# Layer 1's context keys made in an earlier stage, rotary partners by shuffles, and layer 3's self attention reordered

**Trace summary.** One profiled execution on the slowest core, in us unless ns is written; L12 is line 12 of the kernel. 1 busy time (PEld: TensorE's weight loads), 2 busy tenths in 40 slices (PEclk: granted clock), 3 DMA queues, 4 the chain that ended last, 5 costly groups with the idle time before them and its releaser, 6 DMA issues. The chain is left out here.

```text
span 2708.2 us, 49313 instructions
## 1 busy us (share of the span) xinstructions
PE 2336.9 (86%) x18650; PEld 1839.1 (68%) x18657; DVE 1315.9 (49%) x2823; ACT 908.5 (34%) x1585; POOL 659.4 (24%) x1024
## 2 busy tenths in 40 slices
PE   8879999668899899899979997976987779499992
PEld 4647777434588655799958885744866668399992
DVE  3556666676457531112147763654135777611114
ACT  2133333564245311011122223531325667222223
POOL 1722222240223200122211111211321332133332
PEclk9889999889999899999989997987997999799996
DMA  7400000100020000588810003012630000289994
GB/s 282 169 1 1 0 0 1 32 1 0 24 65 2 32 0 0 189 313 310 312 53 0 0 0 94 2 50 63 173 82 4 2 2 3 94 273 325 325 327 144
DMA packets 163418, 254.06 MB, mean 94 GB/s; under 512 B 17600, under 2 KB 124224, under 8 KB 163008
## 3 DMA queue, kind: packets, MB, share of 16 engines
q1 hardware_dynamic: 154048, 230.89, 24.8%
q0 software_dynamic: 9216, 21.06, 2.9%
HBM read 220.26 MB, written 31.13 MB: 93 GB/s over the span
## 5 line engine op out<-in xcount | busy, mean ns | idle before, releaser
L3470 PE MATMUL te_pU<-te_xsT,te_wu 128*128 128x128 f32 x1952 | 236.0, 278 | 1.5 <-DVE te_xsT L3550 1.5
L3470 PEld LDWEIGHTS te_pU<-te_xsT,te_wu 128*128 128x128 f32 x1952 | 233.5, 195 | 5.3 <-issue 2.3
L3491 PE MATMUL te_pY<-te_wd,te_hT 128*128 128x256 f32 x976 | 220.8, 379 | 0.0
L3491 PEld LDWEIGHTS te_pY<-te_wd,te_hT 128*128 128x128 f32 x976 | 180.7, 190 | 22.0
L1236 PE MATMUL x_pB<-early,x_xlT 128*128 128x384 f32 x384 | 137.2, 502 | 4.6 <-DVE x_qn L1463 3.0
L3511 ACT ACTIVATE te_hT<-te_pU 128x512 f32<-128x512 f32 x78 | 46.6, 597 | 243.0 <-PE te_pU L3470 243.0
L2505 DVE TENSOR_REDUCE x_mx<-x_pR 128x8 f32<-128x1024 f32 x64 | 78.5, 1226 | 81.8 <-PE x_pR L2226 81.8
L3509 ACT ACTIVATE te_sg<-te_pG 128x512 f32<-128x512 f32 x44 | 26.3, 597 | 250.4 <-PE te_pG L3470 250.4
L3529 DVE COPY te_ys<-te_pY 128x256 f32<-128x256 f32 x61 | 25.9, 425 | 162.8 <-PE te_pY L3491 162.8
L1236 PEld LDWEIGHTS x_pB<-early,x_xlT 128*128 128x128 f32 x384 | 70.9, 195 | 47.6 <-issue 5.4
L3524 DVE TENSOR_TENSOR te_hT<-te_pU,te_sg 128x512 f32<-128x512 f32 x44 | 30.4, 692 | 149.7 <-ACT te_sg L3509 149.7
(11 more groups left out here) (661 smaller groups left out, 5672.8 us busy)
## 6 DMA issues: line engine op xcount, KB each, us to landing
te_wu<-in_L_ffn_w_upT SPq DMA_DIRECT2D x39, 1024.0 KB, 5.6
te_wd<-in_L_ffn_w_downT SPq DMA_DIRECT2D x39, 1024.0 KB, 5.7
te_wu<-in_L_ffn_up SPq DMA_DIRECT2D x22, 1024.0 KB, 4.9
te_wg<-in_L_ffn_gate SPq DMA_DIRECT2D x22, 1024.0 KB, 6.9
te_wd<-in_L_ffn_down SPq DMA_DIRECT2D x22, 1024.0 KB, 7.6
moe_first<-in_L_ffn_W SPq DMA_DIRECT2D x8, 1024.0 KB, 8.6
xs_slots<-zeros SPq DMA_DIRECT2D x1, 5120.0 KB, 15.9
ys_slots<-zeros SPq DMA_DIRECT2D x1, 5120.0 KB, 28.7
```

The source lines that it names most:

```text
L3470: ins = pe.matmul(out[g][:, m, :], w[:, k, bass.ts(PER * g + m, P)], xsT[:, k, :], start=(k == 0), stop=(k == KD - 1))
L3491: ins = pe.matmul(pY[u][:, 0, :], hT[:, k, :], wd[u][:, k, :], start=(k == 0), stop=(k == KH - 1))
```

**Old kernel.**

- time, median of 3 runs (lowest to highest): 2711.71 us (2708.34 to 2713.37)
- the profiled execution: own time, span: 2710.03 us, 2708.2 us
- PE busy: 2336.9 us (86%)
- PEld busy: 1839.1 us (68%)
- DVE busy: 1315.9 us (49%)
- ACT busy: 908.5 us (34%)
- POOL busy: 659.4 us (24%)
- layer 0's feed-forward, layer 1's recurrent block: within 505 to 600 us, 600 to 735 us
- layer 1's cross attention: about 740 to 930 us
- layer 3's self attention, then its cross attention: about 2070 to 2220 us, 2220 to 2340 us

**Task.**

```python
# layer 1, cross attention: 16 heads of 16, rotary positions on queries and keys
def apply_rope(x, cos, sin):
    d = x.shape[-1] // 2
    x1, x2 = (x[..., :d], x[..., d:])
    c = cos[None, None, :, :d]
    s = sin[None, None, :, :d]
    return jnp.concatenate([x1 * c - x2 * s, x1 * s + x2 * c], axis=-1)
q = apply_rope(proj(query, Wq, bq, Lq), q_cos, q_sin)
k = apply_rope(proj(key, Wk, bk, Lk), k_cos, k_sin)      # key = context
v = proj(value, Wv, bv, Lk)                              # value = context
scores = jnp.einsum('bhqd,bhkd->bhqk', q, k) * scale
attn = jax.nn.softmax(scores, axis=-1)
out = jnp.einsum('bhqk,bhkd->bhqd', attn, v)
return out.transpose(0, 2, 1, 3).reshape(B, Lq, DIM) @ Wo.T + bo
```

**Patch.** Four things are changed. Layer 1's context keys are projected in layer 0's feed-forward, by their own weight tile, copied with their bias by ScalarE to `core.keys1`; in the recurrent block VectorE shuffles them to their partners and GpSimd rotates them. In layer 1's cross attention the query is projected once, and the partner of its sine product is a `stream_shuffle` of VectorE; the stage's order of work becomes that of the other cross attentions. In layer 3's self attention ScalarE copies the projected query plainly and GpSimd spreads it over the heads' rows, and queries, keys and values are made at other places of the turn. Spent semaphores are cleared at the start of each stage, without the barrier.

```diff
     def __exit__(self, *a):
         ended = self.ctx.__exit__(*a)
-        core = self.core
-        core.spent += self.sems
-        if len(core.spent) > 90:
-            self.nc.clear_and_free_semaphores(core.spent)
-            self.nc.all_engine_barrier()
-            core.spent = []
+        self.core.spent += self.sems
         return ended
...
     def block(self):
+        core = self.core
+        if core.spent:
+            self.nc.clear_and_free_semaphores(core.spent)
+            core.spent = []
         return self.ctx.enter_context(self.nc.Block())
...
# layer 0's feed-forward, TensorE
+            def context_keys(b):
+                if b == 0:
+                    pe.wait_ge(wk_loaded, 16)
+                if b:
+                    pe.wait_ge(tail.xT_stored, b + 1)
+                for t in range(KD):
+                    for k in range(KD):
+                        ins = pe.matmul(pK[:, t, :], wk[:, k, bass.ts(t, P)], core.CT[:, k, bass.ts(b, P)],
+                                        start=(k == 0), stop=(k == KD - 1))
+                ins.then_inc(k_ready, 1)
+
             for n in TURNS:
                 if live(n - 2):
                     hidden_transposes(n - 2)
                 if live(n + 1):
                     gate_and_up(n + 1)
+                if live(n - 3):
+                    context_keys(n - 3)
                 if live(n + 2):
                     input_transposes(n + 2)
                 if live(n - 2):
                     down(n - 2)
                 if live(n - 3):
+                    since(pe, k_stored, n - 3)
                     tail.tensor(pe, n - 3)
# ... and ScalarE, after inputs(n + 2) and before rounded(n)
+            def context_keys(b):
+                if b == 0:
+                    core.x1.wait(act)
+                since(act, k_ready, b)
+                for t in range(KD):
+                    ins = act.activation(core.keys1[:, t, bass.ts(b, P)], pK[:, t, :], ACT.Identity,
+                                         bias=core.x1.bkc[:, t:t + 1])
+                ins.then_inc(k_stored, 1)
...
# layer 1's recurrent block, GpSimd
+            def rotate(i):
+                pool.wait_ge(shuffled, i + 1)
+                k, k2 = over_blocks(core.keys1, chunks[i]), over_blocks(turned, chunks[i])
+                pool.tensor_tensor(k, k, table(core.x1.cosT), ALU.mult)
+                rotations.then(pool.tensor_tensor(k2, k2, table(core.x1.sinT), ALU.mult))
+                rotations.then(pool.tensor_tensor(k, k, k2, ALU.add))
+
             for g in range(NG):
                 tail.pool_residual(pool, g, b_out[:])
                 tail.pool(pool, g)
+                if g < 2:
+                    rotate(2 * g)
+                    rotate(2 * g + 1)
# ... and VectorE, after products(g) for g < 2
+            def turn_keys(i):
+                t, here = chunks[i]
+                dve.stream_shuffle(out=turned[:, t, here], in_=core.keys1[:, t, here], mask=swap).then_inc(shuffled, 1)
...
+def partners():
+
+    return [i + DH // 2 if i % DH < DH // 2 else i - DH // 2 for i in range(32)]
...
# attention16, GpSimd
+            def own_query(b):
+                since(pool, q_copied, b)
+                since(pool, t_ready[0], b - 4)
+                for c in range(SLOTS16):
+                    ins = pool.tensor_scalar(qx[b % 4][:, c, :], q32[:, c % KD, :], own_rows[:, c // KD:c // KD + 1],
+                                             bqm[:, c:c + 1], ALU.mult, ALU.add)
+                ins.then_inc(q_stored, 1)
...
                 if own(n - 3):
                     root(n - 3)
+                if own(n + 1):
+                    own_query(n + 1)
+                if own(n - 3):
                     store(n - 3)
...
# TensorE
             for n in TURNS:
                 before_first(n)
                 scores(n, 0)
-                if rope:
...
-                    continue
                 if live(n - 2):
                     attend(n - 2)
+                if own(n + 1) or rope and live(n + 1):
+                    queries(n + 1)
+                if own(n + 1):
+                    keys(n + 1)
                 before_second(n)
                 scores(n, 1)
                 if crossed(n - 3):
                     turn_normal(n - 3)
-                if live(n + 1):
+                if crossed(n + 1) and not rope:
                     queries(n + 1)
-                if own(n + 1):
-                    keys(n + 1)
                 if live(n - 2):
                     turn_output(n - 2)
+                if live(n + 1) and part(n + 1).values is None:
+                    value(n + 1)
                 if live(n):
                     maxima(n)
...
-                if own(n + 1):
-                    value(n + 1)
# ScalarE
+            def copy_query(b):
+                since(act, q_ready, b)
+                since(act, q_stored, b - 1)
+                act.copy(q32[:], pq[:, 0:KD, :]).then_inc(q_copied, 1)
...
                 if live(n - 1):
                     exponentials(n - 1, 1)
                 if live(n - 2):
                     copy_output(n - 2)
-                if crossed(n + 1):
+                if own(n + 1):
+                    copy_query(n + 1)
+                if live(n + 1):
                     key(n + 1)
                 if live(n - 1):
                     exponentials(n - 1, 0)
                 if crossed(n - 3):
                     copy_normal(n - 3)
-                if live(n + 1):
+                if crossed(n + 1):
                     query(n + 1)
-                if own(n + 1):
-                    key(n + 1)
+                if live(n + 1) and part(n + 1).values is None:
+                    value(n + 1)
                 if own(n - 3):
                     turn_back(n - 3)
...
# VectorE
+            def rotate(b):
+                since(dve, q_ready, b)
+                since(dve, q_summed, b - 1)
+                for out, table in ((rq[0], early.cosT), (rq[2], early.sin_partner)):
                     for t in range(KD):
-                        ins = dve.scalar_tensor_tensor(out=out[i][:, t, :], in0=pq[:, KD * i + t, :],
-                                                       scalar=bias[:, t:t + 1], in1=table[:], op0=ALU.add, op1=ALU.mult)
-                ins.then_inc(turned, 1)
+                        ins = dve.scalar_tensor_tensor(out=out[:, t, :], in0=pq[:, t, :], scalar=early.bqc[:, t:t + 1],
+                                                       in1=table[:], op0=ALU.add, op1=ALU.mult)
+                ins.then_inc(q_placed, 1)
+                dve.wait_ge(q_placed, b + 1)
+                dve.stream_shuffle(out=rq[1][:].rearrange("p k n -> p (k n)"), in_=rq[2][:].rearrange("p k n -> p (k n)"),
+                                   mask=partners()).then_inc(q_turned, 1)
```

**Forecast.** TensorE was taken to pace layer 1's cross attention, and no engine to bind layer 3's self attention. From 2711.7 us, less 34 and 18, plus 6 for moved work, it predicted 2666 us, range 2648 to 2688.

**After the run.** Run time went down by 1.6%.

The kernel went from 2710.53 us to 2665.07 us (median of 4 runs, 2660.41 to 2669.24), a ratio of 0.9836 (95% interval 0.9824 to 0.9849). The profiled span went from 2708.2 to 2663.1 us, 45.1 us less.

What follows compares the result with a forecast made beforehand.

Steps and rivals of the forecast that it cites:

- this mechanism: Layer 1's cross attention: TensorE sets the pace, busy 141.8 of 150 us; removing 24 recorded matmuls saves 3.1 us a block.
- that term: Layer 1's cross attention: 2.3 us saved a block times 16, less one more turn to drain, 34 us in all.
- The first is the turn after: Layer 1's cross attention after the change: 8.4 us a block, from the later cross attention's 7.4 plus about 1 for values.
- The chain of rotation, shuffle and sum: Layer 1's cross attention: VectorE, with the shuffle, feeds value matmul and maxima one after the other, hence 8.4 us a block.
- The turn before: Layer 1's cross attention before the change: 10.7 us a block, read from 14 of 16 blocks in 150 us.
- one more turn to drain: Layer 1's cross attention: an extra turn at the end, deducted from 2.3 us times 16 to give 34 us.
- The gain in layer 3's self attention: Layer 3's self attention: from 10 us a block, bound by no engine, to 8.9 us, 18 us saved.
- The wait that the forecast named: Layer 3's self attention: TensorE waits 18.5 us in 14 blocks for ScalarE's key copies, behind four query copies; should go.
- The forecast's 8.9 us: Layer 3's self attention after the change: 8.9 us a block, with VectorE's 7.9 us as the floor.
- The moved work: Feed-forward costs 4 us more; shuffles and GpSimd rotations in the recurrent block cost 2 us; 6 us together.
- The clears: Semaphore clears at stage starts: now once a stage but without a barrier, counted as nothing.
- The rival of the forecast: Both attentions: query spreading and rotate-shuffle-sum-copy chain become last waits, no gain, 6 to 12 us cost, about 2720; slower 0.03.

**Why the total was right and its terms were not.**

A turn is the time from one block of 128 tokens to the next in an attention stage, and one float32 matmul stands in the trace as two recorded ones.

**The main cause of the measured 45 us: TensorE paced layer 1's cross attention, and 24 recorded matmuls a block left it.** The stage went from 195.5 to 148.3 us and a turn from 10.49 to 7.94 us. With all 24 matmuls put back as load into the otherwise changed stage in its old order, the stage grew by 30.4 us and the kernel by 30.0 us (2672.51 to 2702.53 us). With only the eight of the query put back in the new order the turn grew by 0.89 us, 0.11 us a matmul. The forecast had this mechanism right.

**The size of that term was too small: 34 us forecast, 47.2 measured.** Two steps of it failed. The first is the turn after, forecast as 8.4 us: 7.4 us of the later cross attention, and 1 us for the value projection. The 7.4 came from dividing a stretch of 90 us by its 12.15 blocks' worth of matmuls, and the last 14 us of that stretch were the stage running empty; in its steady part this attention turned in 6.75 us. With the value matmuls, busy 16.5 us in 14 blocks, 1.2 us each, that makes 7.9 us, and 7.94 was measured. The chain of rotation, shuffle and sum, which the forecast gave as a reason for its 8.4 us, added next to nothing: TensorE's value matmuls waited for it 0.7 us in 14 blocks. It would have added something without the new order of work: with the old order put back, and all else changed, they waited 9.4 us in 120 us and the turn took 8.33 us. The turn before was read too long as well, 10.7 for 10.49 us, which hid a part of this: the saving of a turn was forecast at 2.3 us and measured at 2.55.

The second step is the stage's ends, forecast to cost 3 us for one more turn to drain. The ends became 9 us shorter instead: 195.5 us less 15 turns of 10.49 leaves 38 us before, 148.3 less 15 of 7.94 leaves 29 us after. From the stage's start to the first addition of the maxima it took 22.2 us before and 14.4 after. With the old order alone put back it took 16.1 us, with the old order and the 24 matmuls 20.7, so 4.6 of these 7.7 us are the matmuls' and 1.6 the order's; no run isolates the other 1.5. From the last addition to the end it took 18.7 us before, 16.7 after and 18.4 with the old order: the new order drains sooner, not later.

**The gain in layer 3's self attention was too large: 18 us forecast, 5.3 measured for it and the cross attention behind it.** The wait that the forecast named, of TensorE for ScalarE's key copies, did go, from 18.5 us to nothing. Two things were misread. The turn of before was taken as 10 us, by counting 14 blocks into a stretch of 140 us that began after the stage's start and went on past its end; it was 9.08 us. And a wait that goes isn't a wait saved: TensorE now waits 12.4 us in 114 us for VectorE's addition of the maxima, VectorE 18.8 us for TensorE's scores, and a turn takes 8.77 us. Each of the two engines waits for the other; that this loop sets the turn is read from these waits, and no run tests it. The forecast's 8.9 us was near; the baseline was wrong. The cross attention behind it gained nothing: its 15 turns took 101.4 us before and after. No run undid this part alone, so the split of the 5.3 us over its edits stays open. In the other runs, which leave this stage as the change made it, it took 1.3 us less to 2.1 us more, so the gain lies somewhere from 3 to 7 us.

**The moved work was priced at 6 us and cost 13.9.** The feed-forward took 5.6 us more, against 4 forecast. The recurrent block took 8.3 us more, against 2. The step that failed was the belief that work on GpSimd beside a stage paced by TensorE costs next to nothing. With the rotation left out the block took 135.6 us instead of 144.7, while the shuffles, 1.30 us each on VectorE, stayed: they are free. The loss begins in one convolution of VectorE, 0.47 and 2.33 us by itself and 2.57 and 8.24 us while GpSimd ran four additions and multiplications of 128x1024 elements back to back. A little later two steps of VectorE's products took 2.73 and 2.05 us beside the rotation, and 1.45 and 0.69 us before. TensorE then waited 4.5 us more for ScalarE's gate and 1.4 us more for VectorE's products, and its 16 matmuls behind the long wait took 10.20 us instead of 7.03, at a granted clock of 0.50 at first. That is 9.1 us.

The Trainium skill, "SBUF — State Buffer", section "Who interferes with whom", says that VectorE and GpSimd share one pair of memory ports and that a VectorE instruction with two inputs in SBUF contends with a GpSimd instruction that reads SBUF. The trace agrees for such instructions: the three later convolution steps stretched from 0.75 to 2.7 us each, and the shuffle, with one input, took 1.30 us beside the same work of GpSimd. The first convolution step reads one tensor and a scalar of each row from SBUF and stretched too, from 0.47 to 2.57 us, so one tensor alone is no safeguard. That the rotation causes the stretching is shown by the run without it; that the ports are the means is not.

**The clears were priced at nothing and gave some 5 us.** The forecast weighed more clears against fewer barriers and let them cancel. With the old clearing alone put back, the kernel took 2668.25 us, where the change's ratio of 0.9836 makes 2663.7 us of the kernel before on the same chip. These 4.6 us are within the measurement's uncertainty. The gaps are clear: at the four boundaries of stages where the old clearing came, all four compute engines stood idle 7.5 us before, 1.4 after and 7.6 with the old clearing, and two other boundaries became 0.9 us longer together.

The sum of the terms, 34 and 18 less 6, is 46 us. The measured parts, 47.2, 5.3 and 6.5 outside these stages, less 13.9, are 45.1 us. The forecast of 2666 us met the measured 2665.07 us by luck: 13 us too little, 13 too much, 8 of unpriced cost and 6 of unpriced gain cancel. The rival of the forecast, a query chain that becomes the last wait and leaves the stage no gain, didn't come: doubling the query's matmuls was paid almost in full on TensorE.

**What to carry to other kernels.**

A stage that one engine fills to 94% gains by each instruction taken from that engine: move what doesn't depend on the stage's input to a stage where the engine idles, and let the order of the rest keep it from waiting. Before a turn is priced, measure it between two like instructions of neighbouring turns, not by dividing a stretch by a number of blocks: three turns were misread that way here, 10.7, 10 and 7.4 us for 10.49, 9.08 and 6.75. A stage's filling and draining shrink with the work of a turn, here by 9 us, and are a term of their own. Work moved to GpSimd isn't free beside VectorE operations with two inputs from SBUF; look where it will run. Here three operations of the rotation, from 669.1 to 677.0 us, met shuffles and a few products, which took VectorE 0.1 us more than before, and the four GpSimd operations behind them met a convolution and cost it 8.

**What the runs showed of the hardware that was not expected.**

VectorE and GpSimd ran in lockstep: four VectorE operations of 0.47 to 0.75 us took 10.8 us beside four of GpSimd of 2.35 to 2.68 us, one for one. VectorE fell to GpSimd's pace, and GpSimd took at most 0.33 us longer there for each than the 2.35 us that such an operation takes alone.

A short wait of TensorE cost more than itself: behind 4.5 us of idling it was granted the lower of its two clock levels, 0.50, and 16 matmuls took 3.2 us longer than the 7.03 us of 16 like them.

A wait that an earlier matmul covers costs nothing: on top of the old order 24 matmuls cost 1.92 us a turn, 0.08 each, but 0.11 each in the order without that wait. The difference fits the 0.65 us a turn that TensorE had waited there for the shuffled query.
